# Adaptive-norm transformer stack: q and k projected by feature in half-head chunks, with 32-row score and attend tiles

## The edit

- q and k are projected with features on the rows: a chunk ("pair") is a [128, 512] PSUM bank holding, for four heads, the first 32 features of each head by 256 tokens and then the second 32. Its six matmuls have 256 columns. v is still projected by token. The columns of the split weights are reordered for this.
- The rotary partner is then the other half of the same bank, written through a reversed index, and one GpSimd add of 128x512 per chunk joins them. No transpose of q or k is left, and neither is the block-diagonal copy of k.
- Scores are 128 fp32 matmuls a tile, of 32 rows, 32 stationary columns and 32 moving columns, on four row strips of the array and into four PSUM banks. Attention times v is 64 fp32 matmuls a tile, with 32 rows, 64 stationary and 32 moving columns, straight from the transposed probabilities; the block-diagonal copy of those is gone too.
- The sums of squares are 64 fp32 matmuls a tile: 128 rows and 32 stationary columns of squares against a 4-column matrix of ones.
- q and k stay unscaled. Norms are refined on GpSimd; the k norms are transposed, stored to DRAM and read back broadcast over rows; GpSimd multiplies them with the q norms (128x512), and VectorE multiplies the scores by the product in PSUM.
- Scores run two tiles, attention three and the feed-forward two turns behind. Scores and attention outputs use the same four banks. Layer-norm steps, the high/low split of the shifted tokens and the low part of weight splits move from VectorE to ScalarE and GpSimd.

The core of the diff; in the parts of TensorE, GpSimd and VectorE only the new lines are shown where the old function stands above:

```diff
 def a_ring_keys():
     keys = []
     for j in range(GT):
+        keys += [("pair", j, 0)]
+        if j == 0:
+            keys += [("mean", 0, 0)]
+        keys += [("pair", j, 1), ("v", j, 0), ("v", j, 1), ("pair", j, 2), ("pair", j, 3)]
+        keys += {0: [("var", 0, 0)], 1: [("up", 1, c) for c in (0, 1, 2)],
+                 2: [("up", 2, c) for c in (3, 4, 5)], 3: [("down", 3, 0)]}[j]
     return keys
...
+        y = sbuf(ctx, "y", [P, 2, 2, NQ, 2, HALF])
+        z = sbuf(ctx, "z", [P, PAIRS, 2, HALF])
+        sq = sbuf(ctx, "sq", [P, PAIRS, 2, HALF])
...
+        rkT = sbuf(ctx, "rkT", [P, SEQ])
+        rk = sbuf(ctx, "rk", [P, 2, 2, HEADS * SEQ])
+        rqk = sbuf(ctx, "rqk", [P, 2, HEADS * SEQ])
+        rk_rows = nc.dram_tensor("rk_rows", [P, SEQ], F32, kind="Internal").ap()
...
+                def spread_k_norms(it, j):
+                    u = it * 2 + j // 2
+                    sp.wait_ge(rkT_done, u + 1)
+                    sp.dma_start(rk_rows, rkT[:, :]).then_inc(rows_done, 16)
+                    sp.wait_ge(rows_done, (u + 1) * 16)
+                    rows = rk_rows.rearrange("(b c) j -> b (c j)", b=TB)
+                    for b in range(TB):
+                        sp.dma_start(rk[SEQ * b:SEQ * b + SEQ, j // 2, :, :].rearrange("p t f -> p (t f)"),
+                                     rows[b:b + 1, :].to_broadcast([SEQ, 2 * HEADS * SEQ])).then_inc(rk_done, 16)
...
+                def project(it, j, q):
+                    u, qk, buf = it * 2 + j // 2, 1 - j % 2, j // 2
+                    if q == 0 and j % 2 == 0:
+                        pe.wait_ge(xs_ready, u + 1)
+                    if q == 0 and j < 2:
+                        pe.wait_ge(wqkv_lo_done, (it >> 3) * 6 + (2, 4)[j])
+                    key = ("pair", j, q)
+                    b = a_ring.bank(key)
+                    wait(pe, a_free[b], a_ring.nth(key, it) - 1)
+                    for half in range(2):
+                        off = qk * INNER + half * 512 + q * P
+                        w = slice(off, off + P)
+                        own = psum[:, b, half * HALF:(half + 1) * HALF]
+                        nc.tensor.matmul(own, wqkv_hi[:, w], xs_hi[:, buf, :], start=True, stop=False)
+                        nc.tensor.matmul(own, wqkv_hi[:, w], xs_lo[:, buf, :], start=False, stop=False)
+                        last = nc.tensor.matmul(own, wqkv_lo[:, w], xs_hi[:, buf, :], start=False, stop=True)
+                    last.then_inc(a_full[b], 1)
+                def sum_squares(it, j):
                     n = it * GT + j
+                    pe.wait_ge(sq_done, n * PAIRS + PAIRS)
+                    if has_tile(it, j, 3):
+                        pe.wait_ge(res_done, n - 2)
+                    for q in range(NQ):
+                        for t in range(2):
+                            for half in range(2):
+                                for b in range(TB):
+                                    tok = t * TILE + b * SEQ
+                                    last = nc.tensor.matmul(
+                                        psum[SEQ * b:SEQ * (b + 1), M, t * HEADS + q * 4:t * HEADS + q * 4 + 4],
+                                        sq[:, q, half, tok:tok + SEQ], ones4[:, :], start=half == 0, stop=half == 1)
+                    last.then_inc(ss_done, 1)
                 def score(it, j):
+                    m, buf, t = it * GT + j - 2, buffer_of(j, 2), j % 2
+                    pe.wait_ge(yadd_done, (it * 2 + j // 2) * 2 * PAIRS)
+                    wait(pe, oT_done, known(m))
+                    for r in range(4):
+                        nc.tensor.matmul(psum[:, T + r, 0:P], ident_bf[:, :], mask_bf[:, :, :],
                                          start=True, stop=False, skip_group_check=True)
+                    for q in range(NQ):
+                        for half in range(2):
+                            for b in range(TB):
+                                tok = slice(t * TILE + b * SEQ, t * TILE + (b + 1) * SEQ)
+                                for r in range(4):
+                                    rows = slice(32 * r, 32 * r + 32)
+                                    last = nc.tensor.matmul(
+                                        psum[SEQ * b:SEQ * (b + 1), T + r, q * SEQ:(q + 1) * SEQ],
+                                        y[rows, buf, 0, q, half, tok], y[rows, buf, 1, q, half, tok],
+                                        start=False, stop=half == 1, skip_group_check=True)
+                    last.then_inc(scores_done, 1)
+                def attend(it, j):
+                    m = it * GT + j - 3
+                    pe.wait_ge(pT_done, m + 1)
+                    pe.wait_ge(s_done, m + 1)
+                    key, then = ("v", (j - 1) % GT, 1), it if j else it - 1
+                    pe.wait_ge(a_free[a_ring.bank(key)], a_ring.nth(key, then))
+                    for r in range(4):
+                        for pair in range(2):
+                            for b in range(TB):
+                                rows = slice(SEQ * b, SEQ * b + SEQ)
+                                for odd in range(2):
+                                    rr, q = (r % 2) * 2 + odd, (r // 2) * 2 + pair
+                                    hh = 4 * q + rr
+                                    last = nc.tensor.matmul(
+                                        psum[64 * odd:64 * odd + 64, T + b, (hh // 2) * SEQ:(hh // 2 + 1) * SEQ],
+                                        v_sb[rows, (j - 3) % 2, hh * HD:(hh + 1) * HD], pT[rows, rr * 4 + q, :],
+                                        start=True, stop=True)
+                    last.then_inc(att_done, 1)
...
                 def turn(it):
                     for j in range(GT):
+                        if has_tile(it, j, 3):
+                            attend(it, j)
+                        if has_front(it):
+                            project(it, j, 0)
+                        if j == 0 and has_ffn(it):
                             mean_x(it)
+                        if has_front(it):
+                            project(it, j, 1)
+                        if has_tile(it, j, 2):
                             score(it, j)
+                            values(it, j)
+                        if has_front(it):
+                            project(it, j, 2)
+                        if has_tile(it, j, 3):
                             project_out(it, j)
+                        if has_front(it):
+                            project(it, j, 3)
+                        if has_ffn(it):
+                            if j == 0:
+                                mean_square(it)
+                            elif j < 3:
+                                ffn_up(it, j, (0, 1, 2) if j == 1 else (3, 4, 5))
+                            else:
+                                ffn_down(it)
+                        if has_front(it):
+                            sum_squares(it, j)
...
-                def block_diagonal(it, j):
...
-                    for b in range(TB):
-                        t = slice(SEQ * b, SEQ * b + SEQ)
-                        last = nc.scalar.copy(bd[t, :, t], pT[t, :, :])
-                    last.then_inc(bd_done, 1)
...
-                def take_qkT(it, j, f):
...
-                    src = psum[:, X0 + b, :].rearrange("p (i t) -> p i t", t=TILE)
-                    if f < 2:
-                        nc.scalar.copy(qT[:, pairs, :], src).then_inc(x_free[b], 1)
-                    else:
-                        nc.scalar.copy(kbd[0:64, pairs, 0, 0:TILE], src[0:64, :, :])
-                        nc.scalar.copy(kbd[64:128, pairs, 1, 0:TILE], src[64:128, :, :]).then_inc(x_free[b], 1)
...
+                def add_partner(it, j, q):
+                    key = ("pair", j, q)
+                    pool.wait_ge(a_free[a_ring.bank(key)], a_ring.nth(key, it))
+                    own = y[:, j // 2, 1 - j % 2, q, :, :]
+                    nc.gpsimd.tensor_tensor(own, own, z[:, q, :, :], ALU.add).then_inc(yadd_done, 1)
...
+                def join_norms(it, j):
+                    m, t = it * GT + j - 2, j % 2
+                    pool.wait_ge(rk_done, (it * 2 + j // 2) * 64)
+                    if t == 0:
+                        pool.wait_ge(rn_done, it * GT + j)
+                    if has_tile(it, j, 4):
+                        pool.wait_ge(s_done, m - 1)
+                    nc.gpsimd.tensor_tensor(
+                        rqk[:, t, :].rearrange("p (r q j) -> p r q j", r=4, j=SEQ),
+                        rk[:, buffer_of(j, 2), t, :].rearrange("p (q r j) -> p r q j", r=4, j=SEQ),
+                        quads(rn[:, 1, t, :]).unsqueeze(3).to_broadcast([P, 4, NQ, SEQ]), ALU.mult).then_inc(rqk_done, 1)
...
-                            for qk, own, ready in ((0, qadd_done, q_ready), (1, kadd_done, k_ready)):
...
-                                t = rcos[:, j % 2, 2 * qk:2 * qk + 2, :].rearrange("p c (h e) -> p (c h) e", e=HD)
```

(154 more changed lines are left out.)

817 lines of the change are left out of this document (342 added, 475 removed).

## The computation

```python
# x: (128, 32, 128) float32; 16 heads of 64; 6 layers
def attn_layer(x, Wqkv, qs, ksc, Wo):
    qkv = x @ Wqkv
    q, k, v = jnp.split(qkv, 3, -1)
    q, k, v = (sh(q), sh(k), sh(v))
    q = l2norm(q) * qs
    k = l2norm(k) * ksc
    q = q * cos * scale + rotate_half(q) * sin * scale
    k = k * cos * inv + rotate_half(k) * sin * inv
    out = local_attention(q, k, v)      # 8 * q k^T, causal mask, softmax, times v
    return out @ Wo

def ffn_layer(x, g, bln, W1, b1, W2, b2):
    xn = (x - mu) / jnp.sqrt(var + 1e-05) * g + bln
    a, gate = jnp.split(xn @ W1 + b1, 2, -1)
    return a * jax.nn.gelu(gate, approximate=False) @ W2 + b2

for i in range(DEPTH):
    x = attn_layer(shift_tokens(x), Wqkv[i], q_scale[i], k_scale[i], Wo[i]) + x
    x = ffn_layer(shift_tokens(x), ln_g[i], ln_b[i], W1[i], b1[i], W2[i], b2[i]) + x
```

## Where the time went without the edit

| what | value |
|---|---|
| time, median of 3 (lowest to highest) | 3510.05 us (3509.69 to 3510.93) |
| profiled execution, time / span | 3510.81 / 3509.0 us |
| TensorE matmul busy | 3147.5 us (90%), 31200 instructions |
| VectorE busy | 3098.7 us (88%) |
| ScalarE busy | 2607.1 us (74%) |
| GpSimd busy | 2023.9 us (58%) |
| mean granted TensorE clock | 0.991 |

### Profiler output for the unedited kernel

How to read it: one execution, slowest core, us unless ns; L and a number is a source line. 1 busy time by engine, 2 the same in 40 slices (tenths; PEclk the granted TensorE clock), 3 DMA queues, 4 the chain that set the end, 5 groups by cost and what they waited for, 6 DMA issues and landing times. The chain is left out here.

```text
span 3509.0 us, 86803 instructions
## 1 busy us (share of the span) xinstructions
PE 3147.5 (90%) x31200; PEld 2454.7 (70%) x31200; DVE 3098.7 (88%) x5343; ACT 2607.1 (74%) x4730; POOL 2023.9 (58%) x1430
## 2 busy tenths in 40 slices
PE   8999798998999998989998999898899998998996
PEld 6777576776767766767766777676677676676774
DVE  6666899999999999999999999989989999999995
ACT  4444587877877787877778777878878787787774
POOL 2222666665666665666656666666666666666662
PEclk9999899999999999999999999999999999999998
DMA  3000000000000000000000000000000000000000
GB/s 106 0 0 0 23 1 0 0 0 0 30 0 0 0 0 0 30 0 0 0 0 0 30 0 0 0 0 6 24 0 0 0 0 6 2 0 0 0 0 24
DMA packets 8625, 24.77 MB, mean 7 GB/s; under 512 B 1310, under 2 KB 3100, under 8 KB 7708
## 3 DMA queue, kind: packets, MB, share of 16 engines
q1 hardware_dynamic: 8172, 24.23, 2.0%
q10 hardware_dynamic: 432, 0.26, 0.0%
HBM read 22.39 MB, written 2.10 MB: 7 GB/s over the span
## 5 line engine op out<-in xcount | busy, mean ns | idle before, releaser
L988 POOL TENSOR_TENSOR rcos<-rcos,rsin 128x512 f32<-128x512 f32 x768 | 986.6, 1307 | 709.6 <-DVE rsin L1065 709.6
L1007 POOL TENSOR_TENSOR rcos<-rcos,rn 128x1024 f32<-128x1024 f32 x384 | 747.8, 1968 | 340.3 <-DVE rn L1093 340.3
L861 ACT ACTIVATE sq<-psum 128x512 f32<-128x512 f32 x768 | 457.9, 596 | 235.0 <-PE psum L700 203.7
L1065 DVE TENSOR_TENSOR rcos<-psum,tab 128x512 f32<-128x512 f32 x768 | 524.7, 683 | 46.1 <-ACT sq L861 41.5
L713 PE MATMUL psum<-ident_sb,rcos 128*128 128x128 f32 x3072 | 469.3, 276 | 97.3 <-DVE x L1119 80.5
L698 PE MATMUL psum<-wqkv_hi,xs_hi 128*128 128x512 f32 x1152 | 540.4, 469 | 18.0 <-DVE xs_lo L1035 18.0
L713 PEld LDWEIGHTS psum<-ident_sb,rcos 128*128 128x128 f32 x3072 | 374.5, 141 | 234.2 <-DVE x L1119 103.2
L1065 DVE TENSOR_TENSOR rsin<-psum,tab 128x512 f32<-128x512 f32 x768 | 522.6, 680 | 0.0
L869 ACT COPY bd<-pT 32x512 f32<-32x512 f32 x768 | 470.9, 613 | 12.6 <-DVE pT L1054 5.2
L750 PE MATMUL psum<-bd,v_sb 128*64 128x128 f32 x6144 | 380.1, 277 | 102.3 <-ACT bd L869 101.3
L1072 DVE TENSOR_REDUCE ss<-sq 128x16 f32<-128x1024 f32 x384 | 460.1, 1198 | 0.0
(11 more groups left out here) (117 smaller groups left out, 5623.5 us busy)
## 6 DMA issues: line engine op xcount, KB each, us to landing
wqkv_sb<-wqkv_dram SPq DMA_DIRECT2D x6, 1536.0 KB, 6.0
wout_sb<-wout_dram SPq DMA_DIRECT2D x6, 512.0 KB, 3.8
out_dram<-xin SPq DMA_DIRECT2D x8, 256.0 KB, 2.0
w_sb<-w_dram SPq DMA_DIRECT2D x6, 341.0 KB, 6.4
xin<-xT_in_dram SPq DMA_DIRECT2D x1, 1792.0 KB, 9.5
w_raw<-wi_dram SPq DMA_DIRECT2D x5, 256.0 KB, 2.7
w_raw<-wo_dram SPq DMA_DIRECT2D x5, 256.0 KB, 3.0
w_sb<-w_dram SPq DMA_DIRECT2D x6, 128.0 KB
```

What stands on the lines that cost most here:

```text
L861: nc.scalar.activation(sq[:, c, :], psum[:, b, :], ACT.Square).then_inc(sq_done, 1)
L988: last = nc.gpsimd.tensor_tensor(c[:, :, own], c[:, :, own], s[:, :, other], ALU.add)
L1007: nc.gpsimd.tensor_tensor(t, t, rn[:, j % 2, HEADS * qk:HEADS * (qk + 1)].unsqueeze(2).to_broadcast([P, HEADS, HD]), ALU.mult).then_inc(re ...
L1065: last = nc.vector.tensor_tensor(dst.rearrange("p (h e) -> p h e", e=HD), src, tab[:, t:t + 1, :].to_broadcast([P, 8, HD]), ALU.mult)
```

## A guess before measuring

TensorE was to bound the kernel: 9.2 us kept plus 5.1 new make 14.3 us a tile; 400 + 192 x 14.3 = 3150 us, plus 100 for stalls, 3250 us. Likeliest range 2900 to 3800 us, chance of faster 0.59.

## On the chip

Change in run time: +45.5%.

The changed kernel takes 5105.55 us (median of 4, 5101.86 to 5120.6) against 3510.49 us: a ratio of 1.455, 95% interval 1.453 to 1.457. It is slower by 1595 us, far outside the forecast range.

The account below looks back on a forecast made before the run.

Parts of the forecast that it names:

- VectorE would stop binding: VectorE in the layers: sheds square sums, the tokens' high split and most layer norm, from 15.0 to about 12 us a tile.
- The price of a short matmul instruction: TensorE: 8 ns for each of 384 score and attention instructions, 16 ns for 128 square-sum ones, 5.1 us a tile.
- the danger at 20 ns each: TensorE short matmuls held by issue or weight load: 10.2 us, tile 19.4 us, about 4130 us; chance of slower 0.38.
- The four row strips: TensorE short matmuls: if four row strips overlap as column strips did, an instruction costs down to 8 ns.
- 9.2 us of old work: TensorE per tile: what stays of 14.6 us once 5.4 us of transposes, scores and attention go.
- 5.1 of new: TensorE per tile: 512 short instructions for scores, attention and square sums, 5.1 us, making a 14.3 us tile.
- The 100 us for the shared banks: Whole kernel: 100 us added for stalls, as scores and attention outputs share four banks.
- The loop from scores to attention: Shared banks: attention, its copy, scores, softmax and transpose form one loop from tile to tile; reason for 100 us of stalls.

## Looking back

### Why the prediction was wrong

**Main cause.** TensorE starves for its own instructions. The change turns about 620 matmul instructions a turn into about 2,280, each with a weight load. The loop of before stayed loaded (13 code packets in the whole run); the new one is loaded again every turn, about 20 packets of 16 KB. Stops inside one group of scores stand 128 matmuls apart, so a packet holds 256 instructions, 128 matmuls with their loads. The changed kernel's trace gives the pace: of the code packets 95% start at least 3.0 us after the one before (the closer ones stand at the jump back to the loop's start), half of them within 3.8 us, and a stopped stretch goes on 2.4 us (median) after the start of the packet ahead of it. Executed at 10 ns each, 128 matmuls last 1.3 us. So dense stretches of 256 (the scores; the square sums with the attention right behind them) run dry: 16.3 us a turn, in 9 stops of 1.8 us at fixed places of the code. The jump back, to code that is no longer loaded, adds 3.6. With the same bfloat16 operands and stages, issuing each short matmul twice instead of once took the kernel from 3658.68 to 5188.6 us, 31.9 us a turn, of which only 10.6 are the added matmuls themselves; that is the number that shows the amount of code to be the cause.

The Trainium skill, "Runtime: NRT & Kernel Launch", section "Instruction fetch mechanics", says that code is refilled in 16 KiB blocks of 256 instructions while the current one runs, and that crossing a block is mostly hidden. The packet size agrees; that it is hidden holds here for long matmuls (1% with the old kernel's loop written out four times) and not for dense short ones, where the measurement decides.

**The clock on top of it.** With TensorE idle in between, its granted clock is at the low level, 1.2 GHz, for 44% of the time in the layers (before: under 1%). All 355 falls there came during a stop of TensorE of over 0.5 us or within 2.2 us of its end. A projection matmul of 256 columns then starts 0.21 us after the last instead of 0.12. That explains most of what the long matmuls took more: 9.2 us a turn in the projections of q, k and v (8.6 by the ones that started at the low level, against the mean of the same ones at the high level), 1.5 in the output projection, 1.4 in the rest. Short work alone does not hold it down: with 32 wide matmuls a tile put in front of and into the dense stretches, and no short one removed, the mean clock went from 0.791 to 0.898 and the time only from 5106 to 5245 us, though 19.7 us a turn were added. The Trainium skill, "TensorE: Matmul & The Clock Gate", section "What's actually happening", describes a gate that activity opens and idleness closes; the traces agree on the falls, all of which come with a stop. Less idle did not always mean a higher clock, though: with short and long matmuls mixed, the idle around the short ones was 18.4 us a turn instead of 20.1 and the mean clock 0.742. What delayed its return there is not shown.

**Point by point.**

- That VectorE would stop binding was right. The forecast was 12 us a tile; it is 213.7 of 500 us, so 0.427 x 98.0 / 4 = 10.5 us a tile. It waits for the others.
- The price of a short matmul instruction was nearly right. The prediction took 8 ns for scores and attention and 16 for square sums, 5.1 us a tile. Measured: 10.7 for scores, 15.8 for attention and 9.8 for square sums, 24.0 us a turn or 6.0 a tile. The sum came that close partly by luck, as attention cost twice its price and the square sums less than theirs. Issue and weight loads, which the prediction named as the danger at 20 ns each, did not hold them; with the idle around them counted in, though, a short instruction cost 21.5 ns (44.1 us over 2,048), the danger's price by another mechanism. The four row strips do overlap: scores start 7 ns apart (median).
- The step that failed is the sum itself: 9.2 us of old work plus 5.1 of new, as if instructions were always at hand and the old work kept its price. The 9.2 us of old work took 12.3 a tile, 12 us a turn more. Left out were the 20 us a turn of idle at the short matmuls, against 100 us in the whole kernel, 2 a turn, that were put down for stalls. The page before had the line to ask about, 13 packets of instructions for 31,200 matmuls, and the diff makes 110,688 of them.
- The 100 us for the shared banks did not decide anything: VectorE and ScalarE wait for TensorE there. The loop from scores to attention bites only once scores are stretched: with short and long matmuls mixed, issue idle fell from 950 to 384 us, but the square sums then waited 462 us for the residual add, TensorE's own instructions took 11 us a turn more at a mean clock of 0.742, and the kernel took 5503.54 us.

**What stays open.** With bfloat16 operands and each short matmul issued once there were still 572 packets, and the kernel took 3658.68 us, 4% over the kernel before, with 7.8 us a turn of idle around them and a mean clock of 0.849. Whether the feature-wise form would win with its code loaded once was not tried, and what keeps the clock low once it has fallen is not shown.

### What to carry to other kernels

Count instructions of TensorE in the loop as well as their time. If a loop's code is loaded again each pass (the instruction queue's packets on the page tell), every 128 matmul and load pairs need about 3.5 us of work (an estimate, between the 3.0 and 3.8 us from packet to packet above); cutting matmuls into many small tiles then buys array overlap with instructions that arrive too late, and the idle lowers the clock for the long matmuls as well. An operand type that halves the instructions of each matmul is worth more there than its array time suggests.

### What the runs showed of the hardware that was not expected

- Sixteen array tiles in turn are issued at about 7 ns an instruction (median between starts), in fp32 and with their own weight loads.
- The code of a loop of some 1,240 TensorE matmuls and loads stayed loaded (13 packets). Loops of some 2,500 (the bfloat16 kernel with each short matmul issued once, 572 packets), of four times 1,240 (262 packets in 11 passes) and of 4,550 (the changed kernel, 956 packets) did not.
- The jump back in a loop that did not stay loaded cost 1.5 to 2.8 us in the old kernel with its loop written out four times, and 3.7 us (median) in the changed one.
